# Causal masks added by small diagonal tiles of the array, input transposes as true transposes, a new order of steps

## What was changed

The full 128x128 identity with a 128-column triangle is replaced by tiles on the diagonal of the identity, of 64x64 in the second layer and 32x32 in the first. Each tile takes its stationary and moving operands from one group of partitions (`r`) and writes to another or the same (`o`). For the second bank of a pair (or the further banks of four) the groups are swapped, so that the tiles of a call lie on different parts of the array; the triangle's copies with their rows moved to those partitions are loaded from memory at the start through ScalarE's DMA queue. The columns of the second layer's mask that are masked throughout read a single column, broadcast. Step XT uses the transpose form of the instruction. The two lists of turns and the number of steps that run a round ahead are new.

```diff
-TURNS1 = ("B3 A B A2 B A2 B A C A6 B C A B A B A B3 A D B A C A D B A B D A B3 C B A D B C A B A B D A2 D A "
...
+TURNS1 = ("A B A B A C A4 B A2 B A2 C B2 A D A B C A D B A2 D B C B4 D A B C A B D B D A2 B A B A2 D B A B A "
...
-AHEAD1, AHEAD3 = (32, 25, 0, 0), (5, 20, 3, 3)
+AHEAD1, AHEAD3 = (36, 31, 0, 0), (5, 19, 3, 3)
...
-        mask_s = sb("mask_s", [128, 384], BF16)
-        mask_t = sb("mask_t", [128, 128], BF16)
+        tri_s = sb("tri_s", [128, 3, 128], BF16)
+        tri_t = sb("tri_t", [128, 4, 128], BF16)
+        full_mask = sb("full_mask", [128, 1], BF16)
...
+        rows64 = lambda n: slice(64 * n, 64 * n + 64)
+        rows32 = lambda n: slice(32 * n, 32 * n + 32)
...
                 for t in range(2):
-                    last = mm(bank[:, t * 128:(t + 1) * 128], src[:, t, :], ident[:, :], start=True, stop=True)
+                    last = nc.tensor.transpose(bank[:, t * 128:(t + 1) * 128], src[:, t, :], ident[:, :])
...
                     for u in range(2):
-                        last = mm(banks[:, u, 128:512], ident_add[:, :], mask_s[:, :], start=False, stop=True,
-                                  skip_group_check=True)
+                        for w in range(2):
+                            r, o = rows64(w ^ u), rows64(w)
+                            diagonal = banks[o, u, 128:384].rearrange("p (n k) -> p n k", n=2)
+                            mm(diagonal, ident_add[r, r], tri_s[r, 2 * u, :].unsqueeze(1).to_broadcast([64, 2, 128]),
+                               start=False, stop=False, skip_group_check=True)
+                    for u in range(2):
+                        for w in range(2):
+                            r, o = rows64(w ^ u), rows64(w)
+                            last = mm(banks[o, u, 384:512], ident_add[r, r], full_mask[r, :].to_broadcast([64, 128]),
+                                      start=False, stop=True, skip_group_check=True)
...
                         n, c = (4, 0) if part == "low" else (2, 128)
-                        for jj in range(2):
-                            diagonal = banks[:, jj, :].rearrange("p (i k) -> p i k", i=n)[:, :, c:c + 128]
-                            last = mm(diagonal, ident_inf[:, :],
-                                      mask_s[:, 0:128].unsqueeze(1).to_broadcast([128, n, 128]),
-                                      start=False, stop=True, skip_group_check=True)
+                        for w in range(4):
+                            for jj in range(2):
+                                r, o = rows32(w ^ jj), rows32(w)
+                                diagonal = banks[o, jj, :].rearrange("p (i k) -> p i k", i=n)[:, :, c:c + 128]
+                                last = mm(diagonal, ident_inf[r, r],
+                                          tri_s[r, jj, :].unsqueeze(1).to_broadcast([32, n, 128]),
+                                          start=False, stop=True, skip_group_check=True)
...
                     for u in range(2):
-                        diagonal = banks[:, u, :].rearrange("p (j q) -> p j q", j=2)[:, :, 128 * ktile:128 * ktile + 128]
-                        last = mm(diagonal, ident_add[:, :], mask_t[:, :].unsqueeze(1).to_broadcast([128, 2, 128]),
-                                  start=False, stop=True, skip_group_check=True)
+                        for w in range(2):
+                            r, o = rows64(w ^ u), rows64(w)
+                            diagonal = banks[o, u, :].rearrange("p (j q) -> p j q", j=2)[
+                                :, :, 128 * ktile:128 * ktile + 128]
+                            last = mm(diagonal, ident_add[r, r], tri_t[r, 2 * u, :].unsqueeze(1).to_broadcast([64, 2, 128]),
+                                      start=False, stop=True, skip_group_check=True)
...
-                            for j, (bank, r) in enumerate(quad):
-                                diagonal = bank.rearrange("p (k q) -> p k q", k=2)[:, :, 0:128]
-                                last = mm(diagonal, ident_inf[:, :], mask_t[:, :].unsqueeze(1).to_broadcast([128, 2, 128]),
-                                          start=False, stop=True, skip_group_check=True)
-                                if j % 2 == 1:
-                                    last.then_inc(v.full(step, j // 2), 1)
+                            for w in range(4):
+                                for j, (bank, _) in enumerate(quad):
+                                    r = rows32(w ^ j)
+                                    diagonal = bank[rows32(w)].rearrange("p (k q) -> p k q", k=2)[:, :, 0:128]
+                                    last = mm(diagonal, ident_inf[r, r],
+                                              tri_t[r, j, :].unsqueeze(1).to_broadcast([32, 2, 128]),
+                                              start=False, stop=True, skip_group_check=True)
+                                    if w == 3 and j % 2 == 1:
+                                        last.then_inc(v.full(step, j // 2), 1)
...
+        moved = [(tri_x[rows32(n), x, :], inp["tri"][rows32(n ^ x)]) for x in range(1, 4) for n in range(4)]
...
         def _(act):
+            for dst, src in moved:
+                act.dma_start(dst, src).then_inc(consts_in, 16)
             act.wait_ge(consts_ready, 1)
```

More of the change, by code:

```diff
@@ L113, in phase3_streams @@
     return [main(s) for s in AB] + [shared(s) for s in AB]
-TURNS1 = ("B3 A B A2 B A2 B A C A6 B C A B A B A B3 A D B A C A D B A B D A B3 C B A D B C A B A B D A2 D A "
[L117 to L120, removed]
-AHEAD1, AHEAD3 = (32, 25, 0, 0), (5, 20, 3, 3)
+TURNS1 = ("A B A B A C A4 B A2 B A2 C B2 A D A B C A D B A2 D B C B4 D A B C A B D B D A2 B A B A2 D B A B A "
+          "B2 A B D A B A2 B4 A B2 A D A B2 A B2 A2 B2 A")
+TURNS3 = ("B A B2 A2 B2 A5 B A B A3 B2 A3 B A B3 A4 B3 A B8 A B3 A3 B A B A B A B A B3 A2 B2 A B A2 B A4 B A3 "
+          "B2 A2 B A3 B A B A2 B A B A B A B A4 B2 A2 B A2 B A B2 A B2 A D A B A B A D B C A2 B A B A B A B A "
+          "D B3 A2 C A3 B2 A C A B5 A B2 A B4 A B3 A2 B2")
+AHEAD1, AHEAD3 = (36, 31, 0, 0), (5, 19, 3, 3)
 def interleaved(streams, turns, aheads):
@@ L1604, in decoder_program @@
                   (upper[:, :], "upper")]
+        tri_x = flat(prob[0][:, 4:6, :]).rearrange("p (x k) -> p x k", x=4)
+        moved = [(tri_x[rows32(n), x, :], inp["tri"][rows32(n ^ x)]) for x in range(1, 4) for n in range(4)]
         consts_in = sem("consts_in")
@@ L1718, in _ @@
                     ms(va_x[s][64 * i:64 * i + 64, :, 32 * i + 16:32 * i + 17], 1.0)
[L1719 to L1723, removed]
+            ms(full_mask[:, :], -250.0)
+            dve.wait_ge(consts_in, 16 * (len(consts) + len(moved)))
+            ts(tri_s[:, 0, :], tri[:, 0:128], -250.0, None, ALU.mult)
+            ts(tri_t[:, 0, :], tri[:, 128:256], -250.0, None, ALU.mult)
+            ts(tri_s[:, 1:3, :], tri_x[:, 1:3, 0:128], -250.0, None, ALU.mult)
+            ts(tri_t[:, 1:4, :], tri_x[:, 1:4, 128:256], -250.0, None, ALU.mult)
             cp(ident_b[:, :], ident[:, :])
```

## The program it belongs to

```python
def _L0_attn_ref(x, Wqkv, Wout, bout):          # 16 heads of 8
    q, k, v = map(merge_heads, jnp.split(x @ Wqkv.T, 3, axis=-1))
    dots = jnp.einsum('bhid,bhjd->bhij', q, k) * dh ** (-0.5)
    causal_mask = jnp.triu(jnp.ones((t, t), dtype=bool), 1)
    dots = jnp.where(causal_mask, -jnp.inf, dots)
    attn = jax.nn.softmax(dots, axis=-1)
    out = jnp.einsum('bhij,bhjd->bhid', attn, v)
    return out.transpose(0, 2, 1, 3).reshape(b, t, d) @ Wout.T + bout

def _L1_attn_ref(x, W_qkv, b_qkv, W_out, b_out):  # 16 heads of 64
    ...
    scores = jnp.einsum('bqhi,bkhi->bhqk', Q, K) / jnp.sqrt(jnp.float32(HEAD_SIZE))
    mask = jnp.triu(jnp.full((S, S), -10000.0, dtype=scores.dtype), k=1)
    probs = jax.nn.softmax(scores + mask, axis=-1)
    vals = jnp.einsum('bkhi,bhqk->bqhi', V, probs)
    return vals.reshape(B, S, NUM_HEADS * HEAD_SIZE) @ W_out + b_out

x = _layernorm(x + _L0_attn_ref(x, ...))
x = _layernorm(x + _L0_xattn_ref(x, ctx_768, ...))   # cross attention, 8 heads of 16, 64 keys
x = _layernorm(x + _L0_ffn_ref(x, ...))              # 64 experts, 6 per token, and a shared one
x = _layernorm(x + _L1_attn_ref(x, ...))
x = _layernorm(x + _L1_xattn_ref(x, ctx_768, ...))   # cross attention, 16 heads of 64
x = _layernorm(x + _L1_ffn_ref(x, ...))              # a mixture of nested experts with attention
```

## Baseline

| what | value |
|---|---|
| time, median of 3 runs | 2204.01 us (2191.37 to 2214.99) |
| the profiled execution's own time, and its span | 2199.78 us, 2197.8 us |
| TensorE busy (PE) | 1815.6 us, 83% of the span, 17876 matrix multiplications |
| weight loads (PEld) | 1157.8 us, 53%, beside the multiplications |
| VectorE, ScalarE, GpSimd busy | 1131.6 us (51%), 900.0 us (41%), 230.5 us (10%) |
| chain of waits, by engine | PE 70%, DVE 10%, issue 9%, ACT 7%, POOL 2% |
| input transposes by multiplication, `x_tok` (L501) | 192, 33.8 us busy |
| true transposes that the kernel has already (L806) | 192, 34.6 us busy |

### Profiler output for the unedited kernel

The page is one execution under the profiler, slowest core; times in us unless marked ns, Lnnn a source line. Parts: engine busy times, 40 slices in busy tenths (PEclk is TensorE's granted clock), DMA queues, the critical chain, the costliest instruction groups (busy, mean ns, idle before and its releaser), DMA issues.

```text
span 2197.8 us, 45577 instructions
## 1 busy us (share of the span) xinstructions
PE 1815.6 (83%) x17876; PEld 1157.8 (53%) x17876; DVE 1131.6 (51%) x2329; ACT 900.0 (41%) x1625; POOL 230.5 (10%) x392
## 2 busy tenths in 40 slices
PE   4878878888527289899889989979989988998995
PEld 2445444444326256656656655655655665665663
DVE  5466666676523162573464374366256256346434
ACT  2344353443301044454444444444445444454453
POOL 0010010100043200100010010010010010001010
PEclk9898897997755589999999999999999999999997
DMA  8200000000065010010010010000001001000000
GB/s 290 90 15 18 17 15 10 14 18 7 26 106 108 31 34 2 2 40 2 2 39 2 2 39 2 3 20 21 3 1 40 2 2 40 2 3 6 1 2 6
DMA packets 42707, 59.64 MB, mean 27 GB/s; under 512 B 5991, under 2 KB 32721, under 8 KB 42083
## 3 DMA queue, kind: packets, MB, share of 16 engines
q1 hardware_dynamic: 40003, 53.95, 7.6%
q0 software_dynamic: 2560, 3.46, 1.9%
HBM read 39.24 MB, written 19.92 MB: 27 GB/s over the span
## 4 chain that ended last, share of the span: by engine, by line
PE 70%; DVE 10%; issue 9%; ACT 7%; POOL 2%; DMA 1%; PEldq 1%; DVEq 0%; another core or an unknown queue 0%; POOLq 0%; PEld 0%; ACTq 0%
PE psum L517 6%; PE psum L843 6%; PE psum L728 5%; PE psum L646 5%; PE psum L796 3%; PE psum L741 3%; ACT prob L995 3%; PE psum L696 3%; PE psum L501 3%; PE psum L542 3%; PE psum L577 3%; PE psum L530 2%; PE psum L601 2%; PE psum L883 2%; DVE peak L1122 2%
## 5 line engine op out<-in xcount | busy, mean ns | idle before, releaser
L1122 DVE TENSOR_REDUCE peak<-psum 128x4 bf16<-128x1024 f32 (+2 forms) x304 | 368.5, 1225 | 215.0 <-PE psum L577 124.1
L995 ACT ACTIVATE prob<-psum 128x1024 f32<-128x1024 f32 (+2 forms) x384 | 340.1, 916 | 333.1 <-PE psum L650 166.3
L1289 POOL TENSOR_TENSOR rstd<-moments,eps 128x2 f32<-128x2 f32 x96 | 18.9, 197 | 1605.4 <-DVE moments L1040 1605.4
L646 PE MATMUL psum<-qt,kt 64*128 64x256 f32 x1024 | 131.7, 376 | 0.0
L728 PE MATMUL psum<-prob,v_big 128*64 128x256 f32 x1024 | 124.6, 385 | 0.0
L1105 DVE TENSOR_REDUCE peak<-psum 128x8 bf16<-128x512 f32 x64 | 41.3, 688 | 160.6 <-PE psum L584 160.6
L601 PE MATMUL psum<-kb,qb 32*128 32x512 bf16 x320 | 70.5, 445 | 45.8 <-ACT prob L995 21.3
L1151 DVE TENSOR_TENSOR qt<-qt,psum 128x1024 f32<-128x1024 f32 x64 | 78.0, 1219 | 45.2 <-PE psum L823 45.2
L1129 DVE RECIPROCAL rsum<-psum 128x128 f32<-128x128 f32 x32 | 30.7, 958 | 127.2 <-PE psum L741 99.9
L796 PE MATMUL psum<-prob,va 128*32 128x256 f32 (+1 forms) x1536 | 92.8, 361 | 1.2 <-ACT prob L995 1.1
L728 PEld LDWEIGHTS psum<-prob,v_big 128*64 128x64 f32 x1024 | 67.8, 136 | 48.2 <-issue 17.4
(11 more groups left out here) (242 smaller groups left out, 3498.9 us busy)
## 6 DMA issues: line engine op xcount, KB each, us to landing
zd<-kx SPq DMA_DIRECT2D x24, 512.0 KB, 5.8
union<-zd SPq DMA_DIRECT2D x16, 768.0 KB, 5.1
xg<-union SPq DMA_DIRECT2D x16, 192.0 KB, 2.0
v_big<-in_w1T SPq DMA_DIRECT2D x4, 704.0 KB
prob<-in_w3T SPq DMA_DIRECT2D x4, 704.0 KB
kt<-in_w2T SPq DMA_DIRECT2D x4, 704.0 KB
union<-in_x SPq DMA_DIRECT2D x16, 128.0 KB, 2.2
union<-in_xT SPq DMA_DIRECT2D x16, 128.0 KB, 2.2
```

The lines of the kernel that those rows point to most:

```text
L646: mm(banks[:, u, j * 256:(j + 1) * 256], kt[s][r, c, ktile * 128:(ktile + 1) * 128], qt[s][r, c, :], start=False, stop=False, skip_group_c ...
L995: nc.scalar.activation(prob[s][:, slot + 2 * i:slot + 2 * i + 2, 0:n], v.pair(step, i)[:, :, 0:n], ACT.Exp, scale=a.scale).then_inc(v.free ...
L1122: nc.vector.tensor_reduce(dst, src, axis=AX.X, op=ALU.max).then_inc(v.free(step), 1)
```

## On the chip

New time over old: 0.9745, so faster.

The changed kernel took 2147.69 us (median of 10 runs, 2138.58 to 2158.44) against 2203.61 us (median of 10, 2191.36 to 2223.03) for the kernel before in the same runs. The ratio is 0.9745, with a 95% interval from 0.9707 to 0.9782. The profiled execution's span is 2138.9 us, 58.9 us shorter.

A forecast was written before the change was run, and what follows sets the result against it. The prediction took TensorE to bound the kernel where masks are added. Mask work 68 us smaller, weighted to 39 + 18 = 57 us, less a few waits, took 54 us off: 2150 us, range 2112 to 2200 us.

The forecast's parts named there:

- The new order "may cost a few waits": Order of steps: a few added waits, so 54 us are taken off the time where mask work gave 57 us.
- 57 us of saved mask work "leave the end": Both layers: 68 us less mask work, weighted by TensorE's busy share, shortens the kernel by 39 + 18 us.
- The size of the masks: Score and transposed-score masks of both layers: TensorE busy time 212.1 us before, 144 us with tiles at 52 or 38 ns.
- "True transposes bring about nothing.": Transposes in step XT: the transpose form costs what multiplications do, 34.6 and 33.8 us for 192.
- The number of mask instructions: Masks of both layers: 896 full-array multiplications removed, 2816 small ones that can overlap added.
- The rival, sixteen 32x32 tiles that take turns: First-layer transposed scores: 162 ns per tile, 166 us instead of 41, kernel about 2255 us; chance of slower 0.08.

## Afterwards

### Why the prediction was right in its time and wrong in its reason

The main cause of the measured 56 us is the new order of steps in the first layer: the order alone, on the old masks and transposes, took the kernel from 2206 to 2158.6 us (ratio 0.9814, interval 0.9725 to 0.9903), and on top of the new masks and transposes it took it from 2201.5 to 2147.7 us. It acts through TensorE's granted clock. Call half of TensorE's busy time at half clock the cost of the clock, and the rest of its busy time the work at full clock. With the order alone, time at half clock in the first layer fell from 167.6 to 59.1 us and the cost of the clock from 61.6 to 11.4 us, which is 50 of that layer's 58 us, while the work stayed at 397 us. That waits of TensorE bring the clock down, and that the kernel before suffered from this, is shown by adding useless multiplications in the old order where TensorE waits for the layer normalisation, ahead of the router's input transposes: 39 us more work, half-clock time 82.9 us, and a kernel at 2166 us in place of 2207.

The steps of the prediction:

- **The new order "may cost a few waits"**, set against the gain with 3 us. This is the step that failed most. It was priced without a row of its own, and it was worth 48 us. The rows of the kernel before had the hint: a granted clock of 0.82 in the first layer, where it was 0.97 in the second. The prediction read it as a given of the stage, not as something that an order of steps can change.
- **57 us of saved mask work "leave the end"**, from 68 us less mask work weighted with TensorE's busy share. Wrong. With the old order, tiles and true transposes together brought nothing that can be measured (0.9985, interval 0.9951 to 1.0018), and the tiles alone made the kernel slower (1.0133). With the new order they brought some 11 us (2158.6 to 2147.7), and the intervals of the two ratios overlap. In the first layer less work meant more idle time and a lower clock: the tiles took 31 us of work away there and the cost of the clock rose by 28 us. In the second layer they took away hardly any work in all: 29 us off the masks themselves, 4 us off TensorE's total. The busy time of a mask overlaps that of its neighbours, and a full-array projection behind a mask of tiles takes 0.1 us longer: gains of 12.0 us at some masks stand against losses of 7.4 us at others. With the second layer's masks back on the full array the kernel took 2154.2 us, 6.5 us more, which is not clear of noise. In the whole change that layer's work fell by 22 us, of which 14 us go with the transposes (1243.2 to 1229.3 us between two kernels that differ there in them alone) and 4 us with the tiles; the cost of the clock and idle time rose by 10 us. The 12 us by which the layer became shorter are no more than it moves by itself (below), so what they are due to stays open.
- **The size of the masks**, 212 down to 144 us. The total was right (139.9 us), the parts were not. The cheapest of the small tiles in the kernel before cost 38 ns each, which the prediction took as the least that an instruction costs. Sixteen 32x32 tiles cost 21.2 us / 1024 = 21 ns each. The 64x64 tiles cost 85 us instead of 72.
- **"True transposes bring about nothing."** Wrong by a misread count. An fp32 multiplication leaves two records in this trace, a true transpose one (the same step left 192 before and 96 after), so the 192 records of the input transposes (`x_tok`) were 96 blocks at 352 ns and the 192 true transposes were 192 blocks at 180 ns. The step that transposes the inputs fell from 33.8 + 15.0 + 12.4 + 12.2 = 73.4 to 21.2 + 7.8 + 7.7 + 7.5 = 44.2 us. Beside the tiles in the old order the transposes were worth 33 us (2234.2 to 2201.5).
- **The number of mask instructions**, given as 896 removed and 2816 added, was added up wrongly: 960 and 3328. The terms of the sum used the right counts.
- **The rival, sixteen 32x32 tiles that take turns** at 162 ns each, did not come about: sixteen run in 0.33 us. Its time was also added up wrongly: 91 us more in the first layer, on 2204 us less the 54 us of gain, are 2241 us and not 2255.

So 2150 us was a sum of a large gain that did not arrive and a large gain that was not seen. That it came within 3 us of the measured time was luck.

The Trainium skill, "TensorE: Matmul & The Clock Gate", section "A second HAM failure mode: psum-queue depth-cycling", says that frequent short idle times of TensorE between groups, as it cycles through PSUM banks, can make the clock go back and forth between its two levels, and that this costs throughput. This case agrees in that short waits were enough: at four of seven places of the kernel before, waits of 1.21 and 1.55 us went with 17.1 us at half clock.

What stays open: which of the old order's waits decide, and why the clock fell at four of those seven places and not at the other three. Filling the router's wait was enough in the kernel before and not beside the tiles and true transposes, where half-clock time stayed at 214 us; 154 us of that follow two waits of the score steps, of 0.99 and 0.96 us, which no run filled. Nor was the list of turns tried apart from the steps that run ahead. The second layer's time also moves on its own: two kernels with the same second layer had 1417.7 and 1432.9 us there, so a few us there in one execution carry no weight.

### What to carry to other kernels

In a stage where TensorE's granted clock is well below full, first split its busy time by the clock; half of what runs at half clock is lost, and cheaper instructions need not win it back: here they alone made the loss larger. There, try an order that closes TensorE's waits before taking work off it; useless multiplications put into a wait are a quick test of whether the clock is the matter, though a failed test speaks only for the wait that was filled. Price a smaller tile together with the step behind it: if that one uses the full array, the change of shape can eat the gain.

### What the runs showed of the hardware that was not expected

- The clock can fall at short waits. TensorE was at half clock for 17.1 us, and busy for 16.08 of them, at two waits of 1.21 and 1.55 us; it had been busy for 11.56 of the 17.1 us before. This came at four of seven such places.
- Added work can pay: 160 useless multiplications (39.1 us busy) made the kernel 2% faster.
- Sixteen 32x32 tiles of 256 columns take 0.33 us together, four 64x64 ones 0.30 us.
- A full-array fp32 projection of two 512-column multiplications takes 1.06 us until the next step after 64x64 tiles, and 0.95 us after a full-array mask (medians of 18 places at full clock).
- An fp32 transpose by multiplication cost 352 ns of busy time, in transpose form 221 ns (`x_tok`, 96 blocks each).
